# Spreading the softmax reciprocals on GpSimd instead of VectorE in a two-layer graph network

## The chip, the cores and the metric

The kernel runs on one core of a Trainium2 chip. A core has five engines that run their own instruction streams and meet only at semaphores: TensorE (PE in the profile; its weight loads are PEld), VectorE (DVE), ScalarE (ACT), GpSimd (POOL) and SyncE (SP), which here only issues DMAs. The metric is the device time of one execution in microseconds (us); lower is better.

## The reference

For each of 32 graphs with 256 nodes and 256 features, two residual layers follow each other. The first is a masked attention with 8 heads of width 32, the second a neighbour sum over the same adjacency:

```python
h = jnp.maximum(_layernorm(x, axis=-1), 0.0)
x = x + attention(h, adj)      # scores masked where adj == 0, softmax, @ v, @ Wo.T + bo
h = jnp.maximum(_layernorm(x, axis=-1), 0.0)
x = x + (deg[None, :, None] * (h @ Wi.T + b) + einsum('ij,bjo->bio', adj, h @ Wj.T))
```

The softmax of a head divides each row of exponentials by its sum. The kernel weighs V with the undivided exponentials and multiplies the result by the reciprocal of the sum afterwards.

## The kernel before

A graph is held as 128 partitions x 2 halves (`TT`) x 256 features. Weights and adjacency stay in SBUF; the work is a software pipeline over graphs. Each engine has a function `step(at)` that names its tasks in a fixed order, and `at(-k)` is graph i-k in step i, so that one step works on about six graphs at once. The first ten steps and the last ones are written out with numbers; the twenty between them are a loop (`Fori`) of two steps each, in which semaphore targets are in registers. Nothing reorders the tasks: each engine takes its own list in order and waits at semaphores. The eight PSUM banks are shared by many tiles, and `bank_read` on TensorE makes a writer wait for the last reader of its bank.

The tasks that matter here, for graph n:

- `exps` (L307, ACT) makes the exponentials PR of a head and adds their row sums into DEN.
- `denominators` (L486 to L494, DVE) takes the reciprocal of the 16 sums per partition into RD, and then copies each of them to 32 places, so that RDX has a value for each of 256 features: two copies of 128x256, one for each half.
- `turn_denominators` (L694, PE) transposes RDX into PSUM, `copy_denominators` (L346, ACT) copies that to RS, and `normalise` (L501, DVE) multiplies.
- `turn_hidden` (L707, PE) transposes the second layer's normalised rows XN2, which `norm_2` (L264, POOL) makes; `hidden_hi` (L358, ACT) and then `hidden_lo` (L519, DVE) read that from PSUM banks 4 and 5 and split it into GT.
- `scores` (L658, PE), first half c = 0, writes head 0 into bank 4, and so waits for `hidden_lo` of the graph two before it (`gt_ok`).

```python
if c == 0:
    bank_read(n, ((gt_ok, -2), (qlo_ok, 0), (pt_ok, -1, 2, 4)), ...)
```

One step of VectorE begins `q_lo(-3)`, `copy_v(-3)`, `denominators(-4)`, `hidden_lo(-5)`, then the row minima of `scores`. One step of GpSimd is `rsqrt_2(-5)`, `norm_2(-5)`, `rsqrt_1(-1)`, `add_deg_bias(-5)` (L274, X1B), `norm_1(-1)` (L235, XN), `attended_lo(-4)` (L248, OT), `add_out_bias(-3)`. TensorE's step has `turn_hidden(-5)`, `turn_probs(-4)` twice (L679), `weigh(-4)` (L690), `scores(-3)` first half, `turn_denominators(-4)` in this order.

Of the kernel before, what the change touches and what calls it, by code (L numbers as in the profile page):

```python
# [12 lines left out]
P = 128  # L13
# [4 lines left out]
def graph_layers(nc, x, qk_weights, other_weights, biases, bias_rows, adjacency, ident, out):  # L18

    B, N, D = x.shape  # L20
    TT = N // P
    FC = D // P
    HD = 32
    H = D // HD
# [7 lines left out]
    with ExitStack() as ctx:  # L32
# [6 lines left out]
        def sem(name):  # L39
            return ctx.enter_context(nc.semaphore(name))  # L40
# [23 lines left out]
        def two(name, shape, dt=F32):  # L64
            return [sb(f"{name}_{i}", shape, dt) for i in range(2)]
# [11 lines left out]
        PR = two("PR", [P, H, TT, N])  # L77
        MN = two("MN", [P, H, TT])
        DEN = two("DEN", [P, H, TT])
        RD = two("RD", [P, H, TT])  # L80
        RDX = two("RDX", [P, TT, H, HD])
        RS = sb("RS", [P, FC, N])
        PT = two("PT", [P, H // 2, 2, 2 * N])
# [28 lines left out]
        def by_halves(dst):  # L112
# [8 lines left out]
        mj_mm, a_mm, ht_mm, r_mm, hthi_ok, qhi_ok, khi_ok, exp_ok, pt_ok = (  # L121
            sem(n) for n in ("mj_mm", "a_mm", "ht_mm", "r_mm", "hthi_ok", "qhi_ok", "khi_ok", "exp_ok", "pt_ok"))
# [1 line left out]
            sem(n) for n in ("othi_ok", "gthi_ok", "mjhi_ok", "r_ok", "st1_ok", "ht_ok", "qlo_ok", "klo_ok", "v_ok"))  # L124
        min_ok, rd_ok, of_ok, x1_ok, st2_ok, gt_ok, mj_ok, mib_ok, out_ok = (
            sem(n) for n in ("min_ok", "rd_ok", "of_ok", "x1_ok", "st2_ok", "gt_ok", "mj_ok", "mib_ok", "out_ok"))
        dve_bn1, dve_bn2, dve_rd, dve_passed, pool_passed, rs1_ok, xn1_ok, xb_ok, ot_ok = (
            sem(n) for n in ("dve_bn1", "dve_bn2", "dve_rd", "dve_passed", "pool_passed", "rs1_ok", "xn1_ok", "xb_ok", "ot_ok"))
        rs2_ok, xn2_ok, x1b_ok, pe_passed, ve1_ok, ve2_ok = (
            sem(n) for n in ("rs2_ok", "xn2_ok", "x1b_ok", "pe_passed", "ve1_ok", "ve2_ok"))  # L130
        x_loaded = [sem(f"x_loaded_{i}") for i in range(2)]
        xr_loaded = [sem(f"xr_loaded_{i}") for i in range(2)]
        stored = [sem(f"stored_{i}") for i in range(2)]
# [6 lines left out]
        def wait(eng, s, value):  # L140
            if isinstance(value, int) and value <= 0:
                return
            eng.wait_ge(s, value)

        def stand_alone(eng, passed):
            eng.sem_inc(passed, 1)
# [18 lines left out]
        def run(task, graph, *args):  # L165
            if graph is not None:
                task(*graph, *args)
# [49 lines left out]
        @block.gpsimd  # L217
        def _(pool):
            pool.memset(minus_half[:], -0.5).then_inc(setup_pool, 1)
            pool.wait_ge(setup_pool, SETUP_POOL)  # L220

            def rsqrt_1(n, half, p):
                pool.wait_ge(st1_ok, n + 1)
                stand_alone(pool, pool_passed)
                pool.tensor_scalar(ve1[p][:], mv1[p][:, :, 1], LN_EPS, None, ALU.add).then_inc(ve1_ok, 1)
                pool.wait_ge(ve1_ok, n + 1)
                pool.tensor_tensor(rs1[p][:], ve1[p][:], minus_half[:], ALU.pow).then_inc(rs1_ok, 1)  # L227

            def norm_1(n, half, p):
                pool.wait_ge(rs1_ok, n + 1)  # L230

                wait(pool, ht_mm, n - 1)
                stand_alone(pool, pool_passed)
                for t in range(TT):
                    last = pool.tensor_scalar(XN[p][:, t], X[p][:, t], mv1[p][:, t, 0:1], rs1[p][:, t:t + 1],  # L235
                                              ALU.subtract, ALU.mult)
                last.then_inc(xn1_ok, 1)

            def add_out_bias(n, half, p):
                if is_first(n):  # L240
                    pool.wait_ge(rest_loaded, 2 * N_DMA)
                pool.wait_ge(xr_loaded[p], N_DMA * (half + 1))
                pool.tensor_tensor(XB[p][:], XB[p][:], rows[:, 0:1].to_broadcast([P, TT, D]), ALU.add
                                   ).then_inc(xb_ok, 1)

            def attended_lo(n, half, p):
                pool.wait_ge(othi_ok, n + 1)
                pool.tensor_tensor(OT[p][:, 1], OF[p][:], OT[p][:, 0].bitcast(F32), ALU.subtract  # L248
                                   ).then_inc(ot_ok, 1)

            def rsqrt_2(n, half, p):
                pool.wait_ge(st2_ok, n + 1)
                stand_alone(pool, pool_passed)
                pool.tensor_scalar(ve2[p][:], mv2[p][:, :, 1], LN_EPS, None, ALU.add).then_inc(ve2_ok, 1)  # L254
                pool.wait_ge(ve2_ok, n + 1)
                pool.tensor_tensor(rs2[p][:], ve2[p][:], minus_half[:], ALU.pow).then_inc(rs2_ok, 1)  # L256

            def norm_2(n, half, p):
                pool.wait_ge(rs2_ok, n + 1)

                wait(pool, gt_mm, n - 1)
                stand_alone(pool, pool_passed)
                for t in range(TT):
                    last = pool.tensor_scalar(XN2[p][:, t], X1[p][:, t], mv2[p][:, t, 0:1], rs2[p][:, t:t + 1],  # L264
                                              ALU.subtract, ALU.mult)
                last.then_inc(xn2_ok, 1)

            def add_deg_bias(n, half, p):
                if is_first(n):
                    pool.wait_ge(setup_dve, SETUP_DVE)  # L270
                pool.wait_ge(x1_ok, n + 1)

                wait(pool, mib_ok, n - 1)
                pool.tensor_tensor(X1B[p][:], X1[p][:], deg_bias[:], ALU.add).then_inc(x1b_ok, 1)  # L274

            def step(at):
                run(rsqrt_2, at(-5))
                run(norm_2, at(-5))
                run(rsqrt_1, at(-1))
                run(add_deg_bias, at(-5))  # L280
                run(norm_1, at(-1))
                run(attended_lo, at(-4))
                run(add_out_bias, at(-3))

            pipeline(pool, step)


# [103 lines left out]
        def _(dve):  # L391
# [93 lines left out]

            def denominators(n, half, p):  # L486
                dve.wait_ge(exp_ok, H * (n + 1))
                dve.reciprocal(RD[p][:], DEN[p][:]).then_inc(dve_rd, 1)
                dve.wait_ge(dve_rd, n + 1)

                wait(dve, r_mm, n - 1)
                for t in range(TT):
                    last = dve.tensor_copy(RDX[p][:, t], RD[p][:, :, t:t + 1].to_broadcast([P, H, HD]))  # L493
                last.then_inc(rd_ok, 1)  # L494

            def normalise(n, half, p):
                dve.wait_ge(r_ok, n + 1)
# [71 lines left out]
        def _(pe):  # L569
# [42 lines left out]
            def bank_read(n, last, before=()):  # L612
                for s, away, *head in last + before if isinstance(n, int) else last:
                    k, per = head or (0, 1)
                    graph = min(n + away, B - 1) if isinstance(n, int) else n + away
                    if not (isinstance(graph, int) and graph < 0):
                        wait(pe, s, per * graph + k + 1 if per > 1 else graph + 1)
# [44 lines left out]
            def turn_probs(n, half, p, u):  # L662
                pe.wait_ge(exp_ok, H * n + 2 * u + 2)
                if u == 0:
                    bank_read(n, ((min_ok, 0, 6, 8),), ((gt_ok, -2), (min_ok, 0, 0, 8), (out_ok, -3), (pt_ok, -1, 0, 4)))
                elif u == 1:
                    bank_read(n, ((x1_ok, -1), (min_ok, 0, 7, 8)), ((min_ok, 0, 4, 8), (pt_ok, -1, 1, 4), (pt_ok, -1, 3, 4), (r_ok, -1)))
                elif u == 2:
                    bank_read(n, ((ht_ok, 2),), ((mib_ok, -2), (min_ok, 0, 2, 8), (min_ok, 0, 3, 8), (pt_ok, -1, 2, 4)))
                elif u == 3:  # L670
                    bank_read(n, ((pt_ok, 0, 1, 4),), ((min_ok, 0, 4, 8), (min_ok, 0, 7, 8), (pt_ok, -1, 3, 4), (r_ok, -1), (x1_ok, -1)))
                stand_alone(pe, pe_passed)
                for h in (2 * u, 2 * u + 1):
                    for k in range(TT):
                        for t in range(TT):
                            for g in range(2):
                                rows_g = slice(P // 2 * g, P // 2 * g + P // 2)
                                at_col = P // 2 * (TT * k + t)
                                last = pe.transpose(T_ps[u][:, g, h % 2, at_col:at_col + P // 2],  # L679
                                                    PR[p][rows_g, h, t, P * k:P * k + P], idn[rows_g, rows_g])  # L680
                last.then_inc(t_mm, 1)
# [10 lines left out]
                last.then_inc(o_mm, 1)  # L692

            def turn_denominators(n, half, p):  # L694
                pe.wait_ge(rd_ok, n + 1)
                bank_read(n, ((pt_ok, 0, 3, 4),), ((min_ok, 0, 4, 8), (min_ok, 0, 7, 8), (pt_ok, 0, 1, 4), (r_ok, -1), (x1_ok, -1)))
                stand_alone(pe, pe_passed)
                turn_halves(R_ps, RDX[p].rearrange("p t h d -> p t (h d)"), r_mm)
# [97 lines left out]
```

## Time and profile before

| | |
|---|---|
| three runs | 624.84, 626.97, 627.53 us; median 626.97 |
| profiled execution | 625.6 us, span 623.7 us, mean granted TensorE clock 0.984 |
| busy, share of the span | PE 566.6 us (91%), PEld 496.6 (80%), ACT 516.4 (83%), DVE 512.5 (82%), POOL 343.5 (55%) |
| DVE, the two copies to RDX (L493) | 64 copies, 43.1 us, mean 713 ns |
| DVE, reciprocal (L488) | 32 instructions, 7.8 us, mean 244 ns |
| PE, scores (L658) | idle 23.2 us before matmuls, 51.2 us before weight loads |

The span is the time from the first to the last instruction. A busy share says how full an engine is, not that it sets the pace: with fixed orders on each engine the pace is set by a loop of waits that passes through several of them, and it is found by following what released each start.

### The profile page before, as it was taken

The numbers are of one execution on the slowest core, as the hardware profiler recorded it, in microseconds if no ns is written. First come the engines' busy times: TensorE is split into PE (matmuls) and PEld (weight loads), VectorE is DVE, ScalarE is ACT, GpSimd is POOL, SyncE is SP. The second block draws the span as 40 slices with busy tenths as digits, with TensorE's granted clock in tenths as the row PEclk, the third lists the DMA queues.
The fourth block names the chain that finished last, engine by engine and source line by source line (L and its number), as shares of the span: only waits on it lengthen the run. The fifth ranks groups of instructions, "written<-read, shape, count | busy, mean of one in ns | idle before, by whom it ended". The sixth has DMA issues, their size and how long they took to land.

```text
span 623.7 us, 22894 instructions
## 1 busy us (share of the span) xinstructions
PE 566.6 (91%) x7984; PEld 496.6 (80%) x7984; DVE 512.5 (82%) x1839; ACT 516.4 (83%) x1447; POOL 343.5 (55%) x357
## 2 busy tenths in 40 slices
PE   7679999999999999999999999999999999999874
PEld 7658888888888888778888777788878788888753
DVE  5867889888888988888898888889888888977841
ACT  2689889888888988888898888889888888999830
POOL 5336565556656555665655566565556656553332
PEclk9889999999999999999999999999999999999987
DMA  7101111100111110011111011111101111111001
GB/s 242 41 3 36 36 52 53 53 31 24 53 50 50 50 50 25 25 50 50 50 50 50 17 33 50 50 50 50 50 10 41 50 52 53 37 36 37 18 19 34
DMA packets 28687, 28.36 MB, mean 45 GB/s; under 512 B 1760, under 2 KB 28512, under 8 KB 28640
## 3 DMA queue, kind: packets, MB, share of 16 engines
q1 hardware_dynamic: 28640, 27.73, 14.5%
q8 instruction: 30, 0.49, 0.3%
q14 instruction: 17, 0.14, 0.1%
HBM read 19.34 MB, written 8.39 MB: 44 GB/s over the span
## 4 chain that ended last, share of the span: by engine, by line
PE 52%; DVE 22%; issue 13%; ACT 7%; POOL 5%; POOLq 1%; DVEq 0%; ACTq 0%
PE banks L588 16%; PE banks L581 9%; PE banks L658 8%; DVE PR L398 7%; PE banks L690 6%; PE banks L679 5%; PE banks L603 4%; ACT PT L316 3%; ACT PR L307 3%; POOL XN L264 2%; PE banks L734 2%; DVE RDX L493 2%; DVE Q L409 2%; DVE GT L519 2%; POOL rs L256 2%
## 5 line engine op out<-in xcount | busy, mean ns | idle before, releaser
L307 ACT ACTIVATE PR<-PR,MN 128x256 f32<-128x256 f32 x512 | 253.9, 505 | 6.3 <-DVE MN L398 4.6
L398 DVE CUSTOM_DVE_ANT_0 PR<-banks,mask 128x256 f32<-128x256 f32 x512 | 183.3, 420 | 52.0 <-PE banks L658 52.0
L316 ACT ACTIVATE PT<-banks 128x1024 f32<-128x1024 f32 x128 | 128.0, 1027 | 0.6
L307 ACT ACTIVATION_READ_ACCUMULATOR PR<-PR,MN 128x1 f32 x512 | 100.6, 196 | 0.0
L248 POOL TENSOR_TENSOR OT<-OF,OT 128x512 fp32r<-128x512 f32 x32 | 41.3, 1292 | 105.7 <-ACT OT L352 105.7
L658 PEld LDWEIGHTS banks<-K,Q 32*128 32x128 f32 x1536 | 51.3, 188 | 51.2 <-ACT PT L316 27.1
L679 PE MATMUL banks<-idn,PR 64*128 64x64 f32 x2048 | 83.7, 225 | 4.9 <-issue 2.6
L658 PE MATMUL banks<-K,Q 32*128 32x256 f32 x1536 | 64.2, 298 | 23.2 <-DVE GT L519 13.9
L235 POOL TENSOR_SCALAR XN<-X,mv,rs 128x256 f32<-128x256 f32 x64 | 83.7, 1314 | 0.9 <-POOL rs L227 0.9
L264 POOL TENSOR_SCALAR XN<-X,mv,rs 128x256 f32<-128x256 f32 x64 | 78.1, 1230 | 8.6 <-POOL rs L256 8.6
L679 PEld LDWEIGHTS banks<-idn,PR 64*128 64x128 f32 x2048 | 73.0, 138 | 9.7 <-issue 5.4
L254 POOL TENSOR_SCALAR ve<-mv 128x2 f32<-128x2 f32 x32 | 7.3, 228 | 132.3 <-DVE mv L422 132.3
L690 PE MATMUL banks<-PT,V 128*32 128x256 f32 x1024 | 70.6, 394 | 0.0
L346 ACT ACTIVATE RS<-banks 128x512 f32<-128x512 f32 x32 | 19.1, 598 | 54.0 <-PE banks L603 54.0
L588 PE MATMUL banks<-w_j,GT 128*128 128x256 f32 x384 | 55.3, 294 | 1.5 <-DVE GT L519 1.5
L588 PE MATMUL banks<-w_i,GT 128*128 128x256 f32 x384 | 54.1, 291 | 0.1
L581 PE MATMUL banks<-HT,w_q 128*128 128x256 f32 x384 | 54.1, 291 | 0.0
L588 PE MATMUL banks<-w_v,HT 128*128 128x256 f32 x384 | 51.4, 283 | 2.9 <-DVE w_v L458 2.4
L588 PEld LDWEIGHTS banks<-w_j,GT 128*128 128x128 f32 x384 | 48.6, 192 | 6.1 <-DVE GT L519 1.7
L415 DVE BATCH_NORM_STATS2 bn<-X 128x6 f32<-128x256 f32 x128 | 47.6, 414 | 5.6 <-DMA X<-in_x 4.5
L581 PE MATMUL banks<-HT,w_k 128*128 128x256 f32 x384 | 50.6, 281 | 1.5 <-DVE HT L404 1.5
L588 PE MATMUL banks<-w_o,OT 128*128 128x256 f32 x384 | 49.7, 279 | 2.2 <-POOL OT L248 2.2
(65 smaller groups left out, 1055.4 us busy)
## 6 DMA issues: line engine op xcount, KB each, us to landing
X<-in_x SPq DMA_DIRECT2D x32, 256.0 KB, 3.5
XB<-in_x SPq DMA_DIRECT2D x32, 256.0 KB, 2.8
out<-other_raw SPq DMA_DIRECT2D x32, 256.0 KB, 2.9
other_raw<-in_other_weights SPq DMA_DIRECT2D x1, 1024.0 KB, 7.5
qk_raw<-in_qk_weights SPq DMA_DIRECT2D x1, 512.0 KB, 3.8
adj_both<-in_adjacency SPq DMA_DIRECT2D x1, 512.0 KB, 4.6
rows<-in_bias_rows SPq DMA_DIRECT2D x1, 384.0 KB, 8.8
idn<-in_ident SPq DMA_DIRECT2D x1, 64.0 KB, 3.5
```

The source lines that it names most:

```text
L235: last = pool.tensor_scalar(XN[p][:, t], X[p][:, t], mv1[p][:, t, 0:1], rs1[p][:, t:t + 1], ALU.subtract, ALU.mult)
L248: pool.tensor_tensor(OT[p][:, 1], OF[p][:], OT[p][:, 0].bitcast(F32), ALU.subtract).then_inc(ot_ok, 1)
L264: last = pool.tensor_scalar(XN2[p][:, t], X1[p][:, t], mv2[p][:, t, 0:1], rs2[p][:, t:t + 1], ALU.subtract, ALU.mult)
L307: last = act.activation(PR[p][:, h, t], PR[p][:, h, t], ACT.Exp, scale=-1.0, bias=MN[p][:, h, t:t + 1], accum_out=DEN[p][:, h, t:t + 1])
L316: act.activation(PT[p][:, u], T_ps[u].rearrange("p g h n -> p g (h n)"), ACT.Copy).then_inc(pt_ok, 1)
L398: last = dve.tensor_tensor_reduce(out=PR[p][:, h, t], in0=S_ps[h][:, t], in1=mask[:, t], scale=1.0, scalar=3e38, op0=ALU.add, op1=ALU.min, ...
L415: last = dve.bn_stats(bn[p][:, t], src[p][:, t])
L581: last = pe.matmul(dst[c], w[:, u, k, P * c:P * c + P], src[:, v, :, k].rearrange("p g t i -> p g (t i)"), start=(n == 0), stop=(n == FC * ...
L588: last = pe.matmul(dst[:, t], block(u, k, t), w[:, v, k], start=(n == 0), stop=(n == FC * len(PASSES) - 1))
L658: last = pe.matmul(S_ps[HC * c + a][:, t], Q[p][rows_a, u, c, P * t:P * t + P], K[p][rows_a, v, c], start=(i == 0), stop=(i == len(PASSES) ...
L679: last = pe.transpose(T_ps[u][:, g, h % 2, at_col:at_col + P // 2], PR[p][rows_g, h, t, P * k:P * k + P], idn[rows_g, rows_g])
L690: last = pe.matmul(O_ps[HD * a:HD * a + HD, c].rearrange("p (t g i) -> p t g i", t=TT, g=2), V[p][:, k, HD * h:HD * h + HD], PT[p][:, h // ...
```

## The change

The reciprocal stays on VectorE and is written into a tile laid out half by half. The copies to RDX leave VectorE; GpSimd makes one copy of 128x512 from that tile, in a new task `spread_reciprocals(-4)` between `rsqrt_1(-1)` and `add_deg_bias(-5)`. It waits for the reciprocal (`rd_ok`) and signals a new semaphore `rdx_ok`, for which TensorE's `turn_denominators` now waits. VectorE no longer waits for its own reciprocal (`dve_rd` is gone) and instead waits, before it overwrites RD, for the copy two graphs earlier. TensorE's `turn_probs` gets one more bank wait in the steps that are written with numbers.

```diff
-        RD = two("RD", [P, H, TT])
+        RD = two("RD", [P, TT, H, 1])
...
+            def spread_reciprocals(n, half, p):
+                pool.wait_ge(rd_ok, n + 1)
+
+                wait(pool, r_mm, n - 1)
+                stand_alone(pool, pool_passed)
+                pool.tensor_copy(RDX[p][:], RD[p][:].to_broadcast([P, TT, H, HD])).then_inc(rdx_ok, 1)
+
...
                 run(rsqrt_1, at(-1))
+                run(spread_reciprocals, at(-4))
                 run(add_deg_bias, at(-5))
...
             def denominators(n, half, p):
                 dve.wait_ge(exp_ok, H * (n + 1))
-                dve.reciprocal(RD[p][:], DEN[p][:]).then_inc(dve_rd, 1)
-                dve.wait_ge(dve_rd, n + 1)
-
-                wait(dve, r_mm, n - 1)
-                for t in range(TT):
-                    last = dve.tensor_copy(RDX[p][:, t], RD[p][:, :, t:t + 1].to_broadcast([P, H, HD]))
-                last.then_inc(rd_ok, 1)
+
+                wait(dve, rdx_ok, n - 1)
+                dve.reciprocal(RD[p].rearrange("p t h a -> p h (t a)"), DEN[p][:]).then_inc(rd_ok, 1)
...
-                    bank_read(n, ((min_ok, 0, 6, 8),), ((gt_ok, -2), (min_ok, 0, 0, 8), (out_ok, -3), (pt_ok, -1, 0, 4)))
+                    bank_read(n, ((min_ok, 0, 6, 8),), ((gt_ok, -2), (min_ok, 0, 0, 8), (min_ok, 0, 5, 8), (out_ok, -3), (pt_ok, -1, 0, 4)))
...
             def turn_denominators(n, half, p):
-                pe.wait_ge(rd_ok, n + 1)
+                pe.wait_ge(rdx_ok, n + 1)
```

On VectorE, at the start of a step before the loop, between V and the first row minima (GT is `hidden_lo`, PR,MN the minima), the order was:

```order
L484 TENSOR_TENSOR V<-banks,rows 128x512 [waits o_mm,v_mm]
L488 RECIPROCAL RD<-DEN 128x16 [waits exp_ok]
L493 COPY RDX<-RD 128x256 [waits r_mm,dve_rd]
L493 COPY RDX<-RD 128x256
L519 SCALAR_TENSOR_TENSOR GT<-banks,GT 128x4x64 [waits gthi_ok]
L519 SCALAR_TENSOR_TENSOR GT<-banks,GT 128x4x64
L398 ISA PR,MN<-banks,mask 128x256 [waits s_mm,t_mm]
```

In the same place of the changed kernel (its line numbers are some higher) it is:

```order
L492 TENSOR_TENSOR V<-banks,rows 128x512 [waits o_mm,v_mm]
L498 RECIPROCAL RD<-DEN 128x8x2 [waits rdx_ok,exp_ok]
L523 SCALAR_TENSOR_TENSOR GT<-banks,GT 128x4x64 [waits gthi_ok]
L523 SCALAR_TENSOR_TENSOR GT<-banks,GT 128x4x64
L406 ISA PR,MN<-banks,mask 128x256 [waits s_mm,t_mm]
```

The two copies are gone from between the reciprocal and `hidden_lo`. On GpSimd, in the middle of a step in the loop, the order was:

```order
L227 TENSOR_TENSOR rs_1<-ve_1,minus_half 128x2 [waits ve1_ok]
L274 TENSOR_TENSOR X1B<-X_1,deg_bias 128x512 [waits mib_ok,x1_ok]
L143 REGISTER_ALU [waits rs1_ok]
L235 TENSOR_SCALAR XN<-X,mv_1,rs_1 128x256 [waits ht_mm]
L235 TENSOR_SCALAR XN<-X,mv_1,rs_1 128x256
```

And it is now:

```order
L227 TENSOR_TENSOR rs_1<-ve_1,minus_half 128x2 [waits ve1_ok]
L252 REGISTER_ALU
L143 REGISTER_ALU [waits rd_ok]
L256 COPY RDX<-RD 128x512 [waits r_mm]
L281 TENSOR_TENSOR X1B<-X_1,deg_bias 128x512 [waits mib_ok,x1_ok]
L143 REGISTER_ALU [waits rs1_ok]
```

One copy of 128x512 with a wait for the reciprocal stands ahead of X1B, XN and all that follows in GpSimd's step.

## Rows read from the trace of the kernel before

**Rows 1.** Stages between starts of scores: us; PE, PEld, DVE, ACT, POOL busy; clock.

```profile
56.21:128.07 71.86, 68.98 (x992) 60.79 (x993) 63.09 (x228) 64.45 (x181) 42.73 (x45) 1.00 0.14 43
128.07:510.87 382.80, 359.02 (x5208) 315.25 (x5209) 333.86 (x1197) 335.27 (x945) 224.58 (x233) 1.00 0.14 43
510.87:528.83 17.96, 17.19 (x248) 15.17 (x249) 15.85 (x57) 16.01 (x45) 10.52 (x11) 1.00 0.16 47
528.83:546.42 17.59, 17.27 (x249) 15.27 (x249) 14.90 (x57) 15.56 (x45) 10.00 (x12) 1.00 0.11 33
546.42:563.67 17.25, 17.16 (x252) 15.16 (x249) 14.08 (x53) 15.96 (x46) 9.24 (x9) 1.00 0.10 32
```

**Rows 2.** Chain that ended last, 341 to 350 us: start, us, piece.

```profile
344.24 0.28 DVE RDX L493
344.52 0.99 issue
345.51 0.28 DVE RDX L493
...
346.80 0.98 PE banks L658 x19
```

**Rows 3.** Timeline, 325 to 330 us: start, us, engine line [idle before <-releaser].

```profile
325.28 0.46 PE L603 MATMUL banks<-idn,XN 64*128 64x64 f32 x8 [0.34 <-POOL XN L264]
...
325.72 0.24 DVE L488 RECIPROCAL RD<-DEN 128x16 f32<-128x16 f32 x1
325.78 0.60 ACT L358 ACTIVATE GT<-banks 128x512 fp32r<-128x512 f32 x1 [0.24 <-PE banks L603]
325.92 1.28 POOL L274 TENSOR_TENSOR X1B<-X,deg_bias 128x512 f32<-128x512 f32 x1
326.08 1.46 DVE L493 COPY RDX<-RD 128x256 f32<-128x256 f32 x2
...
326.76 1.07 PE L690 MATMUL banks<-PT,V 128*32 128x256 f32 x16
...
327.47 0.74 DVE L519 SCALAR_TENSOR_TENSOR GT<-banks,GT 128x256 fp32r<-128x256 f32 x2
...
328.56 0.98 PE L658 MATMUL banks<-K,Q 32*128 32x256 f32 x24 [0.74 <-ACT PT L316]
...
329.47 0.46 PE L603 MATMUL banks<-idn,RDX 64*128 64x64 f32 x8
```

**Rows 4.** Timeline, two starts on PE in the steps on either side.

```profile
310.33 0.98 PE L658 MATMUL banks<-K,Q 32*128 32x256 f32 x24 [1.00 <-DVE GT L519]
...
343.33 0.46 PE L603 MATMUL banks<-idn,XN 64*128 64x64 f32 x8 [0.15 <-POOL XN L264]
```

**Rows 5.** Timeline, 561 to 564 us, where the pipeline runs out of graphs.

```profile
561.06 0.47 PE L603 MATMUL banks<-idn,XN 64*128 64x64 f32 x8
...
561.96 0.55 DVE L493 COPY RDX<-RD 128x256 f32<-128x256 f32 x2
562.23 1.94 ACT L316 ACTIVATE PT<-banks 128x1024 f32<-128x1024 f32 x2
562.43 0.74 DVE L519 SCALAR_TENSOR_TENSOR GT<-banks,GT 128x256 fp32r<-128x256 f32 x2
...
563.67 0.98 PE L658 MATMUL banks<-K,Q 32*128 32x256 f32 x24
```

**Rows 6.** What touches RD, whole run: xcount, ns min/median/max, starts.

```profile
L493 DVE COPY RDX<-RD x64: 279/290/1400, 36.7 to 594.8; 128x256 f32<-128x256 f32 x64
L488 DVE RECIPROCAL RD<-DEN x32: 241/243/253, 36.4 to 594.2; 128x16 f32<-128x16 f32 x32
```

**Rows 7.** GpSimd's groups, 128 to 511 us: busy us, mean ns | idle before.

```profile
L235 POOL TENSOR_SCALAR XN<-X,mv,rs 128x256 f32<-128x256 f32 x44 | 57.2, 1306 | 0.0
...
L248 POOL TENSOR_TENSOR OT<-OF,OT 128x512 fp32r<-128x512 f32 x21 | 27.2, 1293 | 61.2 <-ACT OT L352 61.2
L274 POOL TENSOR_TENSOR X1B<-X,deg_bias 128x512 f32<-128x512 f32 x21 | 26.9, 1280 | 0.0
```

More of the change, by code:

```diff
@@ L126, in graph_layers @@
             sem(n) for n in ("min_ok", "rd_ok", "of_ok", "x1_ok", "st2_ok", "gt_ok", "mj_ok", "mib_ok", "out_ok"))
[L127 to L130, printed above, removed]
+        dve_bn1, dve_bn2, dve_passed, pool_passed, rs1_ok, xn1_ok, xb_ok, ot_ok, rs2_ok = (
+            sem(n) for n in ("dve_bn1", "dve_bn2", "dve_passed", "pool_passed", "rs1_ok", "xn1_ok", "xb_ok", "ot_ok", "rs2_ok"))
+        xn2_ok, x1b_ok, rdx_ok, pe_passed, ve1_ok, ve2_ok = (
+            sem(n) for n in ("xn2_ok", "x1b_ok", "rdx_ok", "pe_passed", "ve1_ok", "ve2_ok"))
         x_loaded = [sem(f"x_loaded_{i}") for i in range(2)]
```

## The prediction

> **What bounds the kernel now.** I read the busy time by stage first. The kernel is periodic: in the loop a graph takes 382.80 / 21 = 18.23 us, in the steps written with numbers before it 71.86 / 4 = 17.97, and 17.25 near the end, where the pipeline runs out of graphs [rows 1]. No engine fills its stage by its own work: in the loop DVE is busy 333.86 of 382.80 us, ACT 335.27, POOL 224.58, and PE's 359.02 includes modelled ends [rows 1]. So a loop of waits through several engines sets the 18.23.
>
> The second view is the chain that ended last. In it stands, once in every second graph, a stretch of VectorE that ends in a start of TensorE: a copy to RDX, 0.99 us of nothing, the other copy, `hidden_lo` (GT), then the scores' first half at 346.80 [rows 2]. The timeline shows the same in the step between, where the chain goes another way: reciprocal 325.72 to 325.96, copies 326.08 to 327.54, `hidden_lo` 327.47 to 328.21, scores at 328.56 [rows 3]. There the profile names ACT's PT as the releaser, but the code waits only for the third of the four PT copies, and the end of `hidden_lo` lies 0.35 us ahead of the start. So `hidden_lo` gates the scores in both kinds of step, and it stands in VectorE's order behind the copies. Its own input is ready earlier: ACT ends the high part at 326.38, 1.09 us before `hidden_lo` starts [rows 3].
>
> Why do two copies of 256 columns take 1.46 us? The fastest of them takes 279 ns, the slowest 1400 [rows 6]. In the step shown, GpSimd's X1B runs from 325.92 to 327.20 [rows 3], and the copies end some 0.3 us after it; at 561.96, where X1B is not running into them, both take 0.55 us [rows 5]. The second copy waits for GpSimd. The Trainium skill's page "SBUF — State Buffer" (Who interferes with whom) says that VectorE and GpSimd share one pair of SBUF ports, that a VectorE copy inside SBUF may take it, and that the later one is held for the other's whole instruction. The trace agrees: 0.28 us free, and nothing for 0.99 us between the two halves in the chain. Weighed against the change, the same rule lets the new GpSimd copy hold back any VectorE copy beside it; it leaves the sum alone, since `hidden_lo` reads PSUM. Without the rule the long copy could be the price of reading one value 32 times, which would go to GpSimd with the copy; that is inside the bounds below.
>
> **The change, part by part.**
>
> *The copies leave VectorE.* Between the reciprocal's end and `hidden_lo`'s start lie 327.47 - 325.96 = 1.51 us [rows 3]; all of that goes, contention included. But what is late next is near. `hidden_lo` also waits for ACT's high part, ended 326.38, so it could start at about 326.4 and end at 327.2, and the scores could start at 327.5 with the same 0.35. TensorE itself is the next bound: it is held for XN2, then runs `turn_hidden` from 325.28, 32 transposes and `weigh` (326.76, 1.07 us), and only then may begin scores [rows 3]. What this takes when `hidden_lo` does not gate it is shown near the end: `turn_hidden` 561.06, scores 563.67, 2.61 us, while `hidden_lo` ended at 563.17, 0.50 us ahead [rows 5]. And `turn_hidden` hangs on the previous scores through row minima, statistics and GpSimd's normalisation: 325.28 - 310.33 = 14.95 us in one kind of step, 343.33 - 328.56 = 14.77 in the other [rows 3, 4]. Nothing on that way is touched by the change. So the new period is 14.95 + 2.61 = 17.56 and 14.77 + 2.61 = 17.38, mean 17.47 us; in the numbered steps I take the 17.25 of the end, where the same way sets the pace [rows 1].
>
> *The copy on GpSimd.* Its duration is not in the trace. Bounds: below, the 0.55 us of the two free VectorE copies [rows 5]; above, twice the slowest row per element, 2 x 1.306 = 2.61 for 512 columns [rows 7]. I take X1B's 1.28 [rows 7]: the same 512 outputs, with one operand more. The Trainium skill's "GPSIMD Engine Reference" (Engine selection) advises against GpSimd for elementwise work, about half VectorE's rate with two inputs, but calls one input roughly line-rate; as an estimate from its 1.2 GHz that is 512 / 1.2 = 0.43 us and a start-up, and no run here shows it; the sum would be the same.
>
> What hides it: the reciprocal ends at 325.96, GpSimd gets the signal as late as TensorE gets `hidden_lo`'s, 0.35, so the copy runs from 326.31. TensorE wants RDX 329.47 - 328.56 = 0.91 us after the scores' start [rows 3], which moves to 310.33 + 17.56 = 327.89; less another 0.35 for the signal, RDX must be there at 328.45. So up to 2.14 us cost nothing. Beyond that each microsecond is paid in full, since TensorE is held in order, with `weigh` and the scores' second half behind it: at 2.61 the periods grow by 0.47.
>
> Queued behind the copy on GpSimd are X1B, XN and OT. They slip by about 0.4 of wait and 1.28 of copy. GpSimd then stands idle 61.2 / 21 = 2.9 us before OT in each step [rows 7]; with the period 0.76 shorter, 2.9 - 1.7 - 0.8 = 0.4 us of that cover is left. At a copy of 2.61 OT would come 0.9 us late, on `project_out`'s path.
>
> *At nothing.* The reciprocal's new layout: 16 values as before, 241 to 253 ns in all 32 [rows 6], and 0.42 us are free behind it until ACT's high part is there. VectorE's wait for `rdx_ok` concerns a copy a whole step older. The added bank wait on TensorE is in numbered steps only, and the row minimum it names comes ahead of the one already waited for there. TensorE's clock is granted 1.00 in all five stages [rows 1], and it would get denser, not sparser.
>
> *The sum.* Loop: 382.80 - 21 x 17.47 = 15.9 us. Numbered: 71.86 - 4 x 17.25 = 2.9, 17.96 - 17.25 = 0.7, 17.59 - 17.25 = 0.3 [rows 1]. Fill and drain: nothing, as in the stage of 17.25 `hidden_lo` no longer gates. Together 19.8 us off the profiled execution's 625.6: 605.8. That execution lies 1.4 us under the median of the runs, 626.97, and inside their 2.7; I say 606.
>
> **The rivals.**
>
> *Faster: 600 us.* The 0.2 us by which the loop's steps are slower than 17.25 sit in how late TensorE takes XN2 (0.34 us of idle in one kind of step, 0.15 in the other [rows 3, 4]). If these come from instructions that a shorter wait hides, all stages go to 17.25: 382.80 - 362.25 = 20.6, with 3.9 as above: 24.5 off, 601. For it: the stage of 17.25 has nearly the loop's work on PE and ACT [rows 1]. Against: VectorE has less to do there (14.08 against 15.9 us).
>
> *A copy at its upper bound: 618.* With 2.61 us the periods are 17.94 and 17.72: 6.1 + 1.0 + 0.2 = 7.3 off. For it: rows of GpSimd on 256 columns that take as long as others on 512 [rows 7].
>
> *No change: 626.* The scores wait for PT and not for `hidden_lo`, as the profile says in every second step. Against it: at 563.67 the scores start before both PT copies are over (562.23 + 1.94 = 564.17) [rows 5].
>
> *Slower: 642.* The copy reads the same value 32 times over and GpSimd does that worse than anything in its rows. From 2.14 + 0.76 = 2.9 us on, the gain is gone; from 3.0 on the kernel is over 0.5% slower (3.1 us over some 26 graphs). At 3.5 the periods are 18.83 and 18.61: 12.6 + 2.6 + 0.7 + 1.0, about 17 more, 642. Nothing in the rows is as slow, but nothing in them repeats a value inside a row on GpSimd either.
>
> **How the numbers follow.** The forecast (602 to 612) 0.66, the faster one 0.16, the upper bound 0.07, no change 0.06, slower 0.05. The first three are faster by over 0.5%, which is about what a measurement of this kernel tells from no change: 0.88 after taking off 0.01 for a loss that I don't see, which goes to slower. Same has 0.06, slower 0.06. The range, from the faster case to the copy's upper bound, is 600 to 617.
>
> **What would show it.** L493 gone from VectorE; `hidden_lo` starting within 0.2 us of ACT's high part, no longer of the reciprocal's neighbour; scores 2.6 us after `turn_hidden`; periods near 17.4 in the loop; a GpSimd copy under 2.1 us that lets TensorE pass `turn_denominators` unheld; GpSimd's idle time before OT cut to under 1 us. It is wrong if TensorE idles before RDX's transposes, if ACT's idle before RS grows, or if the period stays at 18.2 with `hidden_lo` early.

## The result and the profile after

The changed kernel takes 597.9 us (median of four runs, 597.7 to 600.33) against 626.44 us for the kernel before on the same chip (624.84 to 627.53): a ratio of 0.9555, 95% interval 0.9522 to 0.9588. The forecast was 606, with a range of 600 to 617. The direction and, in the main, the chain of causes came out as told; the gain is 27.6 us between the two profiled executions (625.6 and 597.97), where 19.8 were forecast, and the time lies below the range.

The busy time by stage, between the same starts of scores as in [rows 1] (us; PE, PEld, DVE, ACT, POOL busy; granted clock; DMA share; GB/s):

```profile
53.11:122.11 69.00, 68.77 (x998) 60.61 (x994) 57.64 (x220) 64.16 (x181) 44.75 (x49) 1.00 0.15 44
122.11:484.99 362.88, 358.01 (x5208) 315.57 (x5209) 303.71 (x1155) 335.32 (x946) 234.20 (x253) 1.00 0.15 46
484.99:502.30 17.31, 17.26 (x249) 15.26 (x249) 14.41 (x55) 15.89 (x46) 11.10 (x13) 1.00 0.17 49
502.30:519.61 17.31, 17.29 (x253) 15.27 (x249) 14.41 (x55) 16.02 (x46) 11.12 (x13) 1.00 0.12 33
519.61:536.85 17.24, 17.16 (x252) 15.12 (x249) 13.62 (x51) 15.93 (x46) 10.18 (x11) 1.00 0.12 32
```

A graph in the loop takes 362.88 / 21 = 17.28 us (18.23 before), in the four numbered steps 17.25, near the end 17.24 to 17.31. All stages now go at one pace. VectorE's busy time in the loop fell from 333.86 to 303.71 us, which is 42 fewer copies and no held one. TensorE's busy time did not change, but the stage around it did.

| stretch, us | before | after | saved | forecast |
|---|---|---|---|---|
| start to third scores | 56.21 | 53.11 | 3.1 | 0 |
| four numbered steps | 71.86 | 69.00 | 2.9 | 2.9 |
| loop, 21 graphs | 382.80 | 362.88 | 19.9 | 15.9 |
| four steps from the loop's end | 70.04 | 69.11 | 0.9 | 1.0 |
| from there to the end of the span | 42.8 | 42.1 | 0.7 | 0 |

The two misses are the loop, by 4.0 us, and the start, by 3.1. The timeline of one loop step, the counterpart of [rows 3] (start, us, engine line, instruction, count [idle before <-releaser]):

```profile
309.71 0.46 PE L607 MATMUL banks<-idn,XN 64*128 64x64 f32 x8 [0.37 <-POOL XN L271]
310.05 1.21 PE L683 MATMUL banks<-idn,PR 64*128 64x64 f32 x32
310.12 0.24 DVE L498 RECIPROCAL RD<-DEN 128x16 f32<-128x16 f32 x1
310.21 0.60 ACT L366 ACTIVATE GT<-banks 128x512 fp32r<-128x512 f32 x1 [0.23 <-PE banks L607]
310.61 0.61 POOL L256 COPY RDX<-RD 128x512 f32<-128x512 f32 x1 [0.22 <-DVE RD L498]
...
310.84 0.76 DVE L523 SCALAR_TENSOR_TENSOR GT<-banks,GT 128x256 fp32r<-128x256 f32 x2 [0.48 <-ACT GT L366]
311.18 1.29 POOL L281 TENSOR_TENSOR X1B<-X,deg_bias 128x512 f32<-128x512 f32 x1
...
311.19 1.07 PE L694 MATMUL banks<-PT,V 128*32 128x256 f32 x16
...
312.19 0.78 PEld L662 LDWEIGHTS banks<-K,Q 32*128 32x128 f32 x24 [0.41 <-ACT PT L324]
312.19 0.98 PE L662 MATMUL banks<-K,Q 32*128 32x256 f32 x24
...
313.10 0.47 PE L607 MATMUL banks<-idn,RDX 64*128 64x64 f32 x8
```

`hidden_lo` starts at 310.84, 0.03 us after ACT's high part ends, and names ACT as its releaser. It ends at 311.60, 0.59 us ahead of the scores; before, it ended 0.35 us ahead of them and set them. From 309.71 on TensorE goes from `turn_hidden` into the transposes, `weigh` and the scores in one unbroken run. The profile names ACT's PT as the releaser of the scores' weight loads, but the scores start 1.00 us after `weigh` starts, as they do in the second half of the step (313.50 and 314.50), so TensorE's own work sets them. GpSimd's copy is over at 311.22, 1.88 us before the transposes that read RDX start, and those have no idle time in front of them.

The tile's row over the whole run (ns least/median/most) gives the duration that the trace of before did not have:

```profile
L256 POOL COPY RDX<-RD x32: 610/612/617, 35.4 to 568.5; 128x512 f32<-128x512 f32 x32
```

The groups of GpSimd in the loop, the counterpart of [rows 7]:

```profile
L235 POOL TENSOR_SCALAR XN<-X,mv,rs 128x256 f32<-128x256 f32 x42 | 51.3, 1233 | 0.0
...
L248 POOL TENSOR_TENSOR OT<-OF,OT 128x512 fp32r<-128x512 f32 x21 | 27.2, 1294 | 27.1 <-ACT OT L360 27.1
...
L256 POOL COPY RDX<-RD 128x512 f32<-128x512 f32 x21 | 12.8, 612 | 5.2 <-DVE RD L498 5.2
```

GpSimd still stands idle before OT, 27.1 / 21 = 1.3 us a step. The page's chain says the same of the bound: TensorE's share of it grew from 52% to 67%, VectorE's fell from 22%.

```profile
PE 67%; DVE 15%; issue 7%; POOL 5%; ACT 4%; POOLq 1%; DVEq 0%
```

### The profile page after: what moved, and what is told of

It is laid out like the page before. It is cut to its first block, busy times and chain, and to the rows that moved or that the text cites. A ratio compares the mean times of both kernels' runs of the same rounds, so it can differ in the third digit from the quotient of the medians.

```text
span 596.2 us, 22904 instructions
## 1 busy us (share of the span) xinstructions
PE 562.8 (94%) x7984; PEld 495.0 (83%) x7984; DVE 471.9 (79%) x1775; ACT 516.2 (87%) x1447; POOL 358.9 (60%) x389
## 4 chain that ended last, share of the span: by engine, by line
PE 67%; DVE 15%; issue 7%; POOL 5%; ACT 4%; POOLq 1%; DVEq 0%
PE banks L592 20%; PE banks L694 10%; PE banks L585 10%; PE banks L683 9%; PE banks L662 8%; DVE PR L406 7%; PE banks L607 5%; PE banks L738 3%; POOL XN L271 3%; ACT PR L315 2%; POOL rs L263 2%; DVE bn L423 2%; DVE other_raw L535 1%; PE banks L576 1%; DVE X L513 1%
## 5 line engine op out<-in xcount | busy, mean ns | idle before, releaser
L271 POOL TENSOR_SCALAR XN<-X,mv,rs 128x256 f32<-128x256 f32 x64 | 78.1, 1231 | 8.1 <-POOL rs L263 8.1
L235 POOL TENSOR_SCALAR XN<-X,mv,rs 128x256 f32<-128x256 f32 x64 | 79.6, 1255 | 0.7 <-POOL rs L227 0.7
L662 PE MATMUL banks<-K,Q 32*128 32x256 f32 x1536 | 62.9, 293 | 2.7 <-DVE MN L406 2.2
L592 PEld LDWEIGHTS banks<-w_v,HT 128*128 128x128 f32 x384 | 47.5, 188 | 3.2 <-DVE w_v L466 2.6
```

Of the source, the lines that this page charges most:

```text
L592: last = pe.matmul(dst[:, t], block(u, k, t), w[:, v, k], start=(n == 0), stop=(n == FC * len(PASSES) - 1))
L662: last = pe.matmul(S_ps[HC * c + a][:, t], Q[p][rows_a, u, c, P * t:P * t + P], K[p][rows_a, v, c], start=(i == 0), stop=(i == len(PASSES) ...
```

## The experiments

The theory: one of VectorE's two copies waits for X1B on GpSimd, `hidden_lo` stands behind it, and the scores behind that; any way of ending this wait gives the same period, and what bounds then is TensorE's own way from `turn_hidden` to the scores, behind the unchanged way from the scores before to `turn_hidden`. The rivals: the gain is VectorE's shorter work; the gain is TensorE's clock; the GpSimd copy costs something of its own.

Which copy waits is not as the prediction has it. In the kernel before, in the step of [rows 3], the two are:

```profile
326.08 1.26 DVE L493 COPY RDX<-RD 128x256 f32<-128x256 f32 x1
...
327.27 0.28 DVE L493 COPY RDX<-RD 128x256 f32<-128x256 f32 x1
```

The first is held: it starts 0.16 us into X1B (325.92 to 327.20) and ends 0.14 us behind X1B's end, and the second runs freely. So it is in all 21 graphs of the loop: 1.25 to 1.40 us for the first, 0.28 for the second. The 0.99 us of nothing in the chain of [rows 2] lie inside the first copy.

**e1: only the order between the engines.** The copies stay on VectorE, and GpSimd waits for them before it starts X1B.

```diff
+            def reciprocals_spread(n, half, p):
+                pool.wait_ge(rd_ok, n + 1)
...
                 run(rsqrt_1, at(-1))
+                run(reciprocals_spread, at(-4))
                 run(add_deg_bias, at(-5))
```

> The kernel before, with both copies to RDX still on VectorE; GpSimd only waits for them (rd_ok) before X1B, so that no GpSimd instruction can run beside them. Theory (the 1.5 us behind the reciprocal are 0.55 us of copying and about 1 us of being held by X1B): copies 0.55 us in every graph, hidden_lo starts about 0.65 us after the reciprocal, and since the changed kernel's hidden_lo starts 0.2 to 0.5 us after it anyway, the period is 17.3 to 17.5 us and the time 598 to 603. Rival (the copies are slow by themselves, and what helped was to take them off VectorE): copies stay at 1.4 us, 624 to 627, or worse since X1B is later.

602.67 us against 623.81 (ratio 0.9628, 0.9575 to 0.9682). The loop's stage and one step of the timeline:

```profile
125.78:489.13 363.35, 358.00 (x5213) 315.30 (x5209) 312.15 (x1197) 335.18 (x946) 221.79 (x232) 1.00 0.15 46
```

```profile
314.18 0.24 DVE L492 RECIPROCAL RD<-DEN 128x16 f32<-128x16 f32 x1
...
314.54 0.49 DVE L497 COPY RDX<-RD 128x256 f32<-128x256 f32 x2
...
314.95 0.75 DVE L523 SCALAR_TENSOR_TENSOR GT<-banks,GT 128x256 fp32r<-128x256 f32 x2
315.11 1.28 POOL L277 TENSOR_TENSOR X1B<-X,deg_bias 128x512 f32<-128x512 f32 x1 [0.69 <-DVE RDX L497]
...
316.23 0.98 PE L662 MATMUL banks<-K,Q 32*128 32x256 f32 x24
```

With X1B behind them the copies take 0.49 us together instead of 1.46 [rows 3], and the loop takes 363.35 us, 17.30 a graph: 19.45 of the 19.92 us that the change saves there. The gain in the loop is the end of the hold, and not less work for VectorE: VectorE still makes its 64 copies. Of the 4.5 us between the profiled executions of e1 (602.46) and of the changed kernel, 3.7 lie ahead of the third scores, which come at 56.82 us here and at 53.11 there; e7 takes that up.

**e8: X1B out of the way, nothing else.** The kernel before, with the order of two calls on GpSimd exchanged.

```diff
                 run(rsqrt_1, at(-1))
-                run(add_deg_bias, at(-5))
                 run(norm_1, at(-1))
+                run(add_deg_bias, at(-5))
```

> The kernel before with two tasks of GpSimd exchanged: XN (norm_1, a tensor_scalar with one tensor operand) ahead of X1B (a tensor_tensor with two). Nothing else is changed; the copies to RDX stay on VectorE and ahead of hidden_lo. Theory (a tensor_tensor on GpSimd holds back VectorE's copy, a tensor_scalar does not; so read from the run with the copies behind hidden_lo): the copies take 0.6 to 0.7 us, the period is 17.3 and the time 598 to 603. Rival (any GpSimd instruction holds the copy until it ends): the copies are held by a half of XN, 1.2 us and more, the period is 18.0 to 18.3 and the time 620 to 627.

603.28 us against 626.68 (ratio 0.9636, 0.9595 to 0.9676); the loop takes 363.33 us from the scores at 126.38 to those at 489.71, again 17.30 a graph. Now `norm_1` (XN) runs beside the copies instead of X1B:

```profile
314.69 0.24 DVE L488 RECIPROCAL RD<-DEN 128x16 f32<-128x16 f32 x1
...
315.06 0.52 DVE L493 COPY RDX<-RD 128x256 f32<-128x256 f32 x2
315.26 2.54 POOL L235 TENSOR_SCALAR XN<-X,mv,rs 128x256 f32<-128x256 f32 x2 [0.29 <-POOL rs L227]
...
315.50 0.74 DVE L519 SCALAR_TENSOR_TENSOR GT<-banks,GT 128x256 fp32r<-128x256 f32 x2
...
317.77 1.29 POOL L274 TENSOR_TENSOR X1B<-X,deg_bias 128x512 f32<-128x512 f32 x1
```

The copies are not held by it. In every second step of e1 and of e8 `hidden_lo` still ends only 0.35 us ahead of the scores, as it did when it set them, so two free copies are just about covered.

**e4: `hidden_lo` ahead of the copies.** The kernel before, with VectorE's order changed; the copies stay where GpSimd is busy.

```diff
-                run(denominators, at(-4))
                 run(hidden_lo, at(-5))
+                run(denominators, at(-4))
```

> The kernel before, with VectorE's order changed alone: hidden_lo stands ahead of the reciprocal and the copies. Theory (the copies are held by whatever GpSimd runs): they now meet X1B's end and XN, take 1 us or more again, and RDX comes 0.3 to 1.4 us too late for TensorE: period 17.6 to 18.7, time 608 to 630. Rival (only the place ahead of hidden_lo mattered, the copies cost 0.55 us anywhere): RDX is just in time, period 17.3, time 598.

One run, 603.22 us; the loop goes at 17.29. That the copies would be held for some 1 us by XN was my expectation, and it fell:

```profile
314.48 1.29 POOL L274 TENSOR_TENSOR X1B<-X,deg_bias 128x512 f32<-128x512 f32 x1
314.97 0.76 DVE L519 SCALAR_TENSOR_TENSOR GT<-banks,GT 128x256 fp32r<-128x256 f32 x2 [0.66 <-ACT GT L358]
...
315.64 0.24 DVE L488 RECIPROCAL RD<-DEN 128x16 f32<-128x16 f32 x1
315.73 2.46 POOL L235 TENSOR_SCALAR XN<-X,mv,rs 128x256 f32<-128x256 f32 x2
316.00 0.64 DVE L493 COPY RDX<-RD 128x256 f32<-128x256 f32 x2
```

Both copies lie wholly inside XN (315.73 to 318.19) and take 0.64 us together, where beside X1B they took 1.46. `hidden_lo`, which reads PSUM, ran inside X1B at its usual 0.76. With `hidden_lo` ahead of the copies the scores do not wait for them, as the prediction argued from positions; but since the copies are not held here either, this run does not tell their place from their hold.

**e5: the GpSimd copy behind X1B.** The changed kernel, with the new copy one place later.

```diff
-                run(spread_reciprocals, at(-4))
                 run(add_deg_bias, at(-5))
+                run(spread_reciprocals, at(-4))
                 run(norm_1, at(-1))
```

> The changed kernel with GpSimd's copy one place later, behind X1B. Theory (the copy of 0.61 us ends 1.5 us before TensorE needs it): 1.29 us later it still is in time, period 17.3, time 597 to 600. Rival (RDX or X1B is on the path by now): each 0.1 us shows as 3 us, up to 640.

One run, 597.77 us, the loop at 17.27: no change.

```profile
309.84 1.29 POOL L281 TENSOR_TENSOR X1B<-X,deg_bias 128x512 f32<-128x512 f32 x1
...
311.07 0.62 POOL L256 COPY RDX<-RD 128x512 f32<-128x512 f32 x1
...
311.67 0.98 PE L662 MATMUL banks<-K,Q 32*128 32x256 f32 x24
312.58 0.33 PEld L607 LDWEIGHTS banks<-idn,RDX 64*128 64x128 f32 x8
```

The copy ends 0.89 us before the transposes of RDX, and TensorE does not wait for it.

**e5b: the GpSimd copy behind X1B and XN.** As e5, with the call behind `norm_1`.

> The changed kernel with GpSimd's copy two places later, behind X1B and XN, which puts it 3.7 us later. Theory (1.5 us of cover, and beyond it TensorE is held in order, so each microsecond is paid in full): TensorE waits about 2.2 us at RDX's transposes in every graph, period 19.3 to 19.6, time 650 to 668. Rival (the wait is taken up by other slack, as TensorE idles elsewhere): period under 18.3, time under 630.

One run, 652.24 us, slower than the kernel before. One step:

```profile
322.01 2.44 POOL L235 TENSOR_SCALAR XN<-X,mv,rs 128x256 f32<-128x256 f32 x2
322.33 0.98 PE L662 MATMUL banks<-K,Q 32*128 32x256 f32 x24
...
324.39 0.61 POOL L256 COPY RDX<-RD 128x512 f32<-128x512 f32 x1
...
325.25 0.47 PE L607 MATMUL banks<-idn,RDX 64*128 64x64 f32 x8 [1.93 <-POOL RDX L256]
```

Here the copy ends at 325.00, and TensorE, held in order, idles 1.93 us. The 21 graphs of the loop (129.13 to 533.66) take 404.53 us, 19.26 a graph, 1.98 over the changed kernel: beyond its cover the copy's lateness is paid in full, the way the prediction's slower rival would have gone. A part is not idle time: TensorE's busy time in that stage is 367.69 instead of 358.01 us at a granted clock of 0.97 instead of 1.00.

**e3: fewer bank waits in the numbered steps.** The changed kernel, where TensorE's numbered steps wait, for graphs from 8 on and as the loop's do, only for the last reader of a bank and not for the earlier ones as well.

```diff
-                for s, away, *head in last + before if isinstance(n, int) else last:
+                for s, away, *head in last + before if isinstance(n, int) and n < 8 else last:
```

> The changed kernel; TensorE's extra bank waits in the steps written with numbers are kept for the first eight graphs only, as the loop has none. Theory (the 2.61 us from turn_hidden to the scores that I took from the last numbered steps holds some 0.15 us of such waits, and the loop's is 2.45): in the steps after the loop it falls from 2.61 to about 2.45, with their periods 0.1 to 0.15 shorter and 0.3 to 0.6 us in all. Rival (the difference comes from the loop's own steps or from the clock): it stays at 2.61.

One run, 600.6 us at a mean granted clock of 0.974. The same step near the end, from `turn_hidden` to the scores, in the changed kernel and in e3:

```profile
534.24 0.47 PE L607 MATMUL banks<-idn,XN 64*128 64x64 f32 x8
...
536.85 0.39 PE L662 MATMUL banks<-K,Q 32*128 32x256 f32 x4
```

```profile
537.02 0.47 PE L607 MATMUL banks<-idn,XN 64*128 64x64 f32 x8
...
539.41 0.86 PE L662 MATMUL banks<-K,Q 32*128 32x256 f32 x19
```

2.61 us against 2.39, with the same matmuls between (the last rows' counts are cut off by the view's window); the steps there go at 17.02 instead of 17.24 to 17.31. So the 2.61 that the prediction carried from the end into the loop holds 0.22 us that go with waits which the loop's code does not have. Half of it, 0.11, lies between `weigh` and the scores (1.11 us from start to start against 1.00), the rest mostly between `turn_hidden` and the transposes behind it (0.36 against 0.27). Whether these waits ever wait for a reader, or only take their own time, is not shown. The loop of e3, whose code is that of the changed kernel, keeps its pace (17.25).

**e6: no loop, and fewer bank waits.** As e3, and all steps written with numbers (`first = B - AHEAD`, the loop over pairs deleted).

> The changed kernel with all steps written with numbers (no loop, so no semaphore targets in registers) and the extra bank waits of TensorE kept for the first eight graphs only. Theory (the period is 14.62 from the scores to turn_hidden, as in the numbered steps, plus 2.39 from there to the next scores, as measured without the extra waits; the loop's 14.72 and 14.95 hold register instructions): 17.0 us for all graphs after the eighth, 0.27 less than the loop's 17.28 in 21 graphs, 590 to 594 us. Rival (the longer program costs instruction loads, or the loop's difference is not in register instructions): period 17.2 or more, 597 to 605 us.

595.66 us (595.43 to 597.45) against 626.68, a ratio of 0.9528 (0.9487 to 0.957); the 590 to 594 that I expected were not reached. I ran it again beside the changed kernel.

> The version without the loop and with fewer bank waits again, beside the changed kernel on the same chip. Theory (period 17.01 against 17.28): 4 to 7 us under the changed kernel at like clocks. Rival (its instruction loads eat that up): less than 2 us under it.

597.13 us (593.69 to 597.53, six runs). The same 21 graphs as the loop's:

```profile
125.79:484.40 358.61, 356.48 (x5208) 314.23 (x5208) 302.70 (x1155) 335.42 (x946) 233.34 (x253) 1.00 0.16 49
```

358.61 / 21 = 17.08, with most steps at 17.01 to 17.03 and a few longer (the longest 17.39), so 4.3 us come off the stage, 0.20 a graph. Most of it, 0.17, lies between the scores and the next `turn_hidden` (14.83 us on average over the loop's twenty steps, 14.66 here) and so comes with the end of the loop and not of the bank waits. Of the 4.3 us 2.2 are left between the medians of one call (597.13 and 599.35, e7), as its start is slower: third scores at 56.88 us. The expected 4 to 7 us were not reached. With e10 it is the fastest version found, by little.

**e7: the changed kernel again.** Is the gain TensorE's clock?

> The changed kernel once more, beside the next two. Theory (2 to 4 us of the first result lie in the first 50 us, where TensorE's granted clock was 1.00 up to 24 us in that execution and 0.5 for stretches in the kernel before's): the period is 17.28 again; the time of an execution goes with its mean clock, 597 to 598.5 us near 0.989 and 600 to 603 near 0.98. Rival (the change itself keeps the clock up at the start): every execution has 0.989 and 597.5 to 598.5 us.

599.35 us (597.47 to 600.69, six runs) against 625.69 (622.53 to 627.08, eleven), a ratio of 0.959 (0.9565 to 0.9615). The period is 17.28 again (362.83 / 21). The stretch before the loop differs between executions of one program, and with it the mean granted clock. The first 24 us, and the 26 behind them, in the profiled execution of the kernel before, then of the changed kernel, then of the changed kernel in this run (columns as in the stages above):

```profile
0.00:24.00 24.00, 17.78 (x124) 16.47 (x124) 14.51 (x35) 7.28 (x13) 13.49 (x18) 0.86 0.58 184
24.00:50.00 26.00, 19.21 (x287) 15.84 (x288) 18.93 (x88) 22.35 (x70) 6.78 (x8) 0.93 0.05 14
```

```profile
0.00:24.00 24.00, 15.99 (x148) 14.96 (x148) 15.91 (x43) 8.03 (x16) 13.61 (x18) 1.00 0.58 184
24.00:50.00 26.00, 20.95 (x298) 18.09 (x291) 19.02 (x82) 24.52 (x75) 10.08 (x12) 0.93 0.07 22
```

```profile
0.00:24.00 24.00, 16.05 (x140) 14.96 (x144) 14.72 (x41) 7.80 (x16) 13.20 (x18) 0.93 0.56 184
24.00:50.00 26.00, 19.80 (x293) 16.47 (x286) 18.43 (x82) 23.02 (x71) 8.32 (x10) 0.93 0.07 22
```

The row of 0.86 mixes two levels: by slices the clock is 0.56 between 14 and 17 us and 0.57 between 20 and 24, near 1.2 GHz, and the changed kernel has 1.00, 2.4 GHz, in both. Ahead of the first, from 7 to 13 us, TensorE was busy for 3.65 us in the kernel before and for 3.85 in the changed one, at 1.00 in both. The changed kernel began once at 1.00 and once at 0.93, and its third scores came at 53.11 and 54.87 us; in e3, whose code is the changed kernel's up to graph 8, they came at 56.94. So the clock of the start is not fixed by the program. All executions with a mean clock of 0.989 that were timed in this study give a fair pair: before 622.53, 622.87, 622.88, 623.11 and 623.74, after 597.47, 597.7, 597.83 and 597.97. The means differ by 25.3 us, and the loop's clock is 1.00 in both: the rival that the gain is the clock falls, but some 2.3 of the 27.6 us between the two profiled executions go with it.

**e10: e8 with e6's two edits.** The copies stay on VectorE.

> The kernel before with XN ahead of X1B on GpSimd (copies to RDX still on VectorE), all steps written with numbers and the extra bank waits for the first eight graphs only. Theory (only the hold by X1B cost anything; where the copies run doesn't matter): as the version without the loop, within 2 us of it, period 17.0. Rival (0.55 us of copies ahead of hidden_lo count once the rest is shorter): period 17.1 to 17.4, 3 to 10 us more.

596.84 us (595.77 to 597.28), a ratio of 0.9546 (0.9522 to 0.9571), where e6 took 597.13 beside it; the same 21 graphs go at 17.07, against 17.08. With the hold gone no difference is left between copying on the one engine and on the other.

## Why the prediction missed its size

**What bounded the kernel: right.** `hidden_lo` gated the scores from behind the copies, and X1B held one of them; that it was the second was misread, it is the first. e1 and e8 take the hold away and e4 takes `hidden_lo` out from behind the copies; each gives 17.29 to 17.30 us a graph without the change. In e8 and e4 the instructions are those of before, and only their order differs. The page "SBUF — State Buffer" of the Trainium skill (Who interferes with whom) says that the later engine is held for the other's whole instruction. For X1B the trace agrees: the first copy ends 0.14 us behind it, and the pair takes 1.46 us beside it and 0.49 without it. For XN it does not: the copies inside XN in e4 took 0.64. There the measurement decides.

**The copies leave VectorE: right.** `hidden_lo` starts 0.03 us after ACT's high part; the 1.51 us are gone and it bounds nothing.

**What is late next, and how much: the failed step.** The prediction put 2.61 us from `turn_hidden` to the scores, read near the end, into the loop: 14.95 + 2.61 and 14.77 + 2.61. The way was the right one. Of its two parts the first held: 309.71 is 14.96 us behind the previous scores (294.75), and in the next step it is 14.71; over the loop's twenty steps the mean is 14.83, where 14.86 were taken. The second was the mis-sized term: it is 312.19 - 309.71 = 2.48 us there and 2.43 in the next, 2.44 on average instead of 2.61. The periods are 17.44 and 17.14 in these two steps, mean 17.28 over the loop's stage instead of 17.47, and 21 x 0.19 = 4.0 us of the miss, nearly all by the second term. e3 shows what the 2.61 held: waits that stand in numbered steps only. The prediction knew of such waits (it has the added one "in numbered steps only"), and yet took a numbered step's time for the loop's, which puts the difference at nothing. In the numbered steps, where they stand, 17.25 came out exactly.

**The faster rival had nearly the loop's pace and not the reason.** It put all stages at 17.25 by a shorter idle time ahead of `turn_hidden`. In the kind of step shown that idle time is 0.37 us after, as it was 0.34 before; the gain is in what follows `turn_hidden`. Its time, 601, is still 3 us above the result.

**"Fill and drain: nothing": failed, mostly by the base.** 3.1 us were saved before the third scores and 0.7 behind the last full step. At like clocks the kernels differ by 25.3 us in all, so some 2.3 of these 3.8 are most likely the start of the profiled execution of before, whose clock I had not read; about 1.5 belong to the change. This is worked out from the times at a mean clock of 0.989 and not shown step by step. The clock of 1.00 that I read was that of the five stages, none of which includes the first 56 us.

Together: 19.8 + 4.0 (loop) + 3.1 (start) + 0.7 (end) = 27.6, the whole gain, with the -0.1 of the four steps behind the loop inside rounding. The range was too narrow by leaving out the spread of the start: its low end was the faster rival without it. That three of the result's four runs had the high clock is luck, and lowers its median; but in e7 the median of six runs is 599.35, still below the range.

**The copy on GpSimd: hidden, as told, and mis-sized without effect.** 1.28 us were taken, with bounds of 0.55 and 2.61; it takes 0.61, close to the lower bound. The Trainium skill's "GPSIMD Engine Reference" (Engine selection) calls one input roughly line-rate and two about half as fast as VectorE. The trace agrees for the copy, with 0.61 us (the estimate was 0.43 and a start-up), and for two inputs, with 1.29 for X1B against 0.68 for VectorE's V of the same size (one of whose inputs is in PSUM); it does not for XN, whose one tensor of 256 columns takes 1.23. The cover of 2.14 us, counted from the copy's start, is 2.49 from the reciprocal's end; e5 uses 1.8 of it (309.89 to 311.69) without cost, and e5b, whose transposes come 2.0 us behind their place (325.25 against 322.33 + 0.91), pays 1.98 a graph. OT's idle time is 1.3 us and not 0.4: 0.7 of that comes from the shorter copy, and XN is shorter as well (1233 ns against 1306).

**Right at nothing:** the reciprocal in its new layout still takes 0.24 us, and TensorE passes `turn_denominators` unheld.

**Still open.** None of e1's, e6's, e8's and e10's runs had a mean clock above 0.983, while six of ten of the changed kernel had 0.986 or more; whether this is chance or their slightly different start is not settled. Executions of e1 and of the changed kernel at 0.983 took 600.28 and 602.46, and 599.05 to 600.69. That e3, with the changed kernel's start, had 0.974 and late third scores speaks for chance, but it is one run. What makes every second step of the loop 0.3 us longer than the other (17.43 and 17.12) is open too.

## What to carry to other kernels

When one copy of a pair takes five times as long as the other, look for what another engine runs beside it before moving the work: exchanging two calls on GpSimd (e8) gave the same pace as the change. A duration carried from one stage of a program to another must come from the same code, waits included; numbered steps with more waits are not the loop. Compare whole times only between executions whose clock at the start is alike, and take the loop's period as the measure of the change.

## What the runs showed of the hardware

VectorE's copy of 128x256 values inside SBUF was held beside GpSimd's TENSOR_TENSOR with two SBUF inputs (1.46 us for the pair, up to 1.40 for one), but hardly beside GpSimd's TENSOR_SCALAR with one (0.64 for the pair; 0.49 free). There GpSimd paid a little: in e8, XN ran 2.54 us beside them, against 2.44 in e1. A GpSimd copy that reads each value 32 times takes 610 to 617 ns for 128x512 values, not slower but twice as fast as its two-input addition of that size (1.29). And waits that TensorE can do without went with 0.22 us of 2.61 between `turn_hidden` and the scores in the numbered steps (e3), on an engine that the profile of the changed kernel calls 94% busy.
